# A GNN stack on one core: slots of sources found by a search, and the pass over all nodes split in two halves over seven stages

**Trace summary.** One profiled execution on the slowest core, in us unless ns is written; L12 is line 12 of the kernel. 1 busy time (PEld: TensorE's weight loads), 2 busy tenths in 40 slices (PEclk: granted clock), 3 DMA queues, 4 the chain that ended last, 5 costly groups with the idle time before them and its releaser, 6 DMA issues. The chain is left out here.

```text
span 3991.1 us, 48152 instructions
## 1 busy us (share of the span) xinstructions
PE 2817.7 (71%) x8712; PEld 1361.4 (34%) x8712; DVE 2972.5 (74%) x11144; ACT 2244.0 (56%) x7436; POOL 2538.4 (64%) x2318
## 2 busy tenths in 40 slices
PE   1565561554699983666677777888888599469997
PEld 1222220221244441444444443444444333134443
DVE  3444445666599986999899998999999433479997
ACT  0222220122488873999788886777777555224443
POOL 1777770566576752666677775777777477248887
PEclk7888875555799995888777778999999799689998
DMA  2999992777455553667655444555555255379996
GB/s 70 269 275 275 271 275 101 187 192 187 113 160 158 158 149 95 210 209 212 185 153 155 150 149 131 161 160 159 163 161 162 73 166 157 98 257 335 326 333 226
DMA packets 742417, 741.12 MB, mean 186 GB/s; under 512 B 98065, under 2 KB 530610, under 8 KB 742116
## 3 DMA queue, kind: packets, MB, share of 16 engines
q1 hardware_dynamic: 698212, 650.88, 53.1%
q0 software_dynamic: 43904, 87.17, 8.8%
HBM read 486.78 MB, written 254.11 MB: 186 GB/s over the span
## 5 line engine op out<-in xcount | busy, mean ns | idle before, releaser
L699 PE MATMUL Q<-WW,U3T 128*128 128x256 f32 x1568 | 503.1, 477 | 0.0
L765 POOL DMA_INDIRECT ARENA<-T,IDX x392 | 378.5, 966 | 126.2 <-issue 106.2
L589 POOL TENSOR_TENSOR X<-X,be2b 128x512 f32<-128x512 f32 x196 | 241.1, 1230 | 291.6 <-ACT UU L659 206.5
L699 PEld LDWEIGHTS Q<-WW,U3T 128*128 128x128 f32 x1568 | 351.1, 235 | 154.4 <-issue 99.8
L879 DVE TENSOR_TENSOR X<-X,c0b 128x512 f32<-128x512 f32 x196 | 136.1, 695 | 305.2 <-DMA X<-in_x_dram 302.7
L1532 POOL DMA_INDIRECT T<-ARENA,ENDN x196 | 198.3, 1012 | 206.9 <-DVE ARENA L1474 152.9
L626 ACT ACTIVATE U<-X,SMnm,SMr 128x128 f32<-128x128 f32 x784 | 320.7, 482 | 0.0
L974 PE MATMUL BK<-ARENA,CC 128*128 128x512 f32 x392 | 241.8, 702 | 87.1 <-ACT ARENA L914 87.1
L765 POOL DMA_INDIRECT ARENA<-in_x_dram,SRC x196 | 202.4, 1033 | 148.2 <-POOLq L98 78.0
L1705 PE MATMUL BK<-ARENA,W2T 128*128 128x512 f32 x392 | 225.6, 683 | 97.6 <-DVE ARENA L1823 97.6
L893 DVE BATCH_NORM_STATS2 STS<-ARENA 128x6 f32<-128x128 f32 x784 | 169.4, 278 | 166.7 <-DMA ARENA<-T,IDX 166.7
(11 more groups left out here) (262 smaller groups left out, 7873.8 us busy)
## 6 DMA issues: line engine op xcount, KB each, us to landing
ARENA<-AL SPq DMA_DIRECT2D x296, 256.0 KB
T<-X SPq DMA_DIRECT2D x196, 258.0 KB, 3.6
ARENA<-T SPq DMA_DIRECT2D x196, 258.0 KB, 3.2
X<-T SPq DMA_DIRECT2D x196, 258.0 KB, 3.9
T<-X SPq DMA_DIRECT2D x196, 256.0 KB, 3.3
X<-in_x_dram SPq DMA_DIRECT2D x195, 256.0 KB, 6.0
out_dram<-O SPq DMA_DIRECT2D x195, 256.0 KB, 3.0
T<-ARENA SPq DMA_DIRECT2D x98, 258.0 KB
```

The costliest lines, as they stand in the source:

```text
L589: pool.tensor_tensor(x, x, be2b[:, :].unsqueeze(1).broadcast_to([P, G, F]), ALU.add).then_inc(d_xb, 1)
L699: last = te.matmul(Q[:, g, :], U3T[s5 % 2][:, g * P:(g + 1) * P], WW3[:, :], start=False, stop=g % 2 == 1)
L765: pool.indirect_dma_start(out=SR[b][:, g, :], out_offset=None, in_=source, in_offset=bass.IndirectOffsetOnAxis(ap=index[:, c * G + g:c * G ...
```

**Old kernel.**

- median of 3 runs: 4007.14 us (4001.94 to 4011.14)
- profiled execution, its span: 3992.89 us, 3991.1 us
- DVE busy: 2972.5 us (74%)
- PE busy: 2817.7 us (71%)
- POOL busy: 2538.4 us (64%)
- ACT busy: 2244.0 us (56%)
- HBM read, written: 486.78 MB, 254.11 MB

**Reference program.**

```python
edge_index = jnp.stack([src, dst])
h = jnp.maximum(_layernorm(x, axis=-1), 0.0)
x = x + _L0_gnn_ref(h, edge_index, ...)      # GAT: softmax over the edges of a destination, elu(out + bias)
h = jnp.maximum(_layernorm(x, axis=-1), 0.0)
x = x + _L1_gnn_ref(h, edge_index, edge_attr_64, ...)   # GAT with edge features, zero where no edge ends
h = jnp.maximum(_layernorm(x, axis=-1), 0.0)
x = x + _L2_gnn_ref(h, edge_index, edge_type_8, ...)    # x2 = h + messages; layer norm of x2 with gamma, beta
h = jnp.maximum(_layernorm(x, axis=-1), 0.0)
x = x + _L3_gnn_ref(h, edge_index, ...)      # GAT with self loops; relu(layer norm) + h
```

**Change tried.** T2 loses its node rows: nothing of x is copied in a0, and nothing is scattered in c0. In their place a0 finds, for each edge, whether its source is the destination of some edge, and in which slot. Each of 128 partitions holds a block of 196 sorted destinations. A product with ones spreads the 512 sources of a chunk over the partitions, a compare marks the blocks that begin at or below each, and twelve products of the marks with the differences of neighbouring blocks bring, for each source, the right block into PSUM, where DVE counts (compare and sum) and ACT sums signs. A row of T2 or T3 that a source needs is then either the slot found or the row of the edge's own copy (in T2) or of the node (in T3).

The dense stream reads x itself. Its first half (x to x3, written to T3) and its second half (x3 read back from T3, to out) have own tables of steps over seven stages, and BY_POOL says in which stage POOL does which of four 128x512 operations; the others fall to DVE.

```diff
-    T2 = dram("T2", (EP + NDC * CH, F + 1))
+    T2 = dram("T2", (2 * EP, F))
...
+            load(blocks[0:P - 1, :], dst[0:(P - 1) * BLK].rearrange("(q j) -> q j", j=BLK))
+            load(blocks[P - 1:P, 0:E - (P - 1) * BLK], dst[(P - 1) * BLK:E].rearrange("(q j) -> q j", q=1))
+            load(blocks_before[1:P, :], dst[0:(P - 1) * BLK].rearrange("(q j) -> q j", j=BLK))
...
+            link(dve.tensor_copy(heads[:, :], fblocks[:, 0:1]))
+            link(dve.memset(heads[0:1, :], -1.0))
+            link(dve.tensor_tensor(steps_up[:, 0:BLK], fblocks, fbefore, ALU.subtract))
+            link(dve.memset(steps_up[:, BLK:BLK + 1], float(BLK)))
+            link(dve.memset(steps_up[0:1, BLK:BLK + 1], 0.0))
+            for part in range(3):
+                link(dve.tensor_copy(BLOCKS[:, part, :], steps_up))
+                if part < 2:
+                    link(dve.tensor_copy(steps_back, BLOCKS[:, part, :]))
+                    link(dve.tensor_tensor(steps_up, steps_up, steps_back, ALU.subtract))
...
-                sync_wait(sp, d_x3, d - 3)
-                sp.dma_start(X[s][:, :, :].rearrange("p g f -> p (g f)"),
-                             T2[bass.ds(d * CH + EP, CH), :].rearrange("(p g) f -> p (g f)", g=G)).then_inc(d_ld[s], 16)
...
+    STAGES = ("a0", "c0", "a1", "c1", "a2", "r", "a3")
+    FIRST_STEPS = dict(zip(STAGES, (41, 49, 41, 41, 18, 9, 0)))
+    SECOND_STEPS = dict(zip(STAGES, (0, 44, 10, 49, 44, 44, 9)))
+    BY_POOL = {"a0": (), "c0": ("c0", "xb", "g2", "xh"), "a1": ("xb", "xh"), "c1": ("xb", "g2", "xh"),
+               "a2": ("xb", "xh"), "r": ("xb", "xh"), "a3": ()}
+    assert sum(FIRST_STEPS.values()) == NDC + 3 and sum(SECOND_STEPS.values()) == NDC + 4
+    def steps(ph, c):
+        i = STAGES.index(ph)
+        spans = []
+        for table in (FIRST_STEPS, SECOND_STEPS):
+            begin = sum(table[p] for p in STAGES[:i])
+            spans.append(range(begin + table[ph] * c // NCH, begin + table[ph] * (c + 1) // NCH))
+        return list(itertools.zip_longest(*spans))
...
+    def at(t, lag):
+        return t is not None and 0 <= t - lag < NDC, (t or 0) - lag
...
+    def dense_sp(sp, ph, c):
+        for t1, t2 in steps(ph, c):
+            ok, d = at(t2, 4)
             if ok:
...
+                sp.wait_ge(e_out, d + 1)
+                rows = min(CH, N - d * CH)
+                sp.dma_start(out[d * CH:d * CH + rows, :].rearrange("(p g) f -> p g f", g=G),
+                             O[d % 3][0:rows // G, :, :]).then_inc(e_ost[d % 3], 16)
+            ok, d = at(t1, 3)
+            if ok:
+                sp.wait_ge(d_x3, d + 1)
+                sp.dma_start(T3[EP + d * CH:EP + (d + 1) * CH, :].rearrange("(p g) f -> p g f", g=G),
+                             UU[d % 4][:, :, :]).then_inc(d_x3st[d % 4], 16)
+            for lag in (0, -1) if t1 == 0 else (-1,):
+                ok, d = at(t1, lag)
+                if ok:
+                    at_least(sp, d_x3, d - 3)
+                    rows = min(CH, N - d * CH)
+                    sp.dma_start(X[d % 4][0:rows // G, :, :],
+                                 x[d * CH:d * CH + rows, :].rearrange("(p g) f -> p g f", g=G)).then_inc(d_ld[d % 4], 16)
+            for lag in (0, -1) if t2 == 0 else (-1,):
+                ok, d = at(t2, lag)
+                if ok:
+                    at_least(sp, e_xh, d - 3)
+                    sp.wait_ge(d_x3st[d % 4], (d // 4 + 1) * 16)
+                    sp.dma_start(X3[d % 4][:, :, :],
+                                 T3[EP + d * CH:EP + (d + 1) * CH, :].rearrange("(p g) f -> p g f", g=G)).then_inc(e_ld[d % 4], 16)
+    def first_bias(eng, d):
+        s = d % 4
+        eng.wait_ge(d_ld[s], (d // 4) * 16 + 16)
+        at_least(eng, d_x3st[s], (d // 4) * 16)
+        eng.tensor_tensor(UU[s][:, :, :], X[s][:, :, :], wide(c0b), ALU.add).then_inc(d_x1, 1)
+    def both_biases(eng, d):
+        eng.wait_ge(d_x1, d + 1)
+        eng.tensor_tensor(X[d % 4][:, :, :], X[d % 4][:, :, :], wide(cb2), ALU.add).then_inc(d_xb, 1)
+    def times_gamma(eng, d):
+        u = UU[d % 4][:, :, :]
+        eng.wait_ge(d_v, d + 1)
+        eng.tensor_tensor(u, u, wide(g2b), ALU.mult).then_inc(d_t, 1)
+    def plus_h(eng, d):
+        eng.wait_ge(e_u3, d + 1)
+        at_least(eng, e_ost[d % 3], (d // 3) * 16)
+        eng.tensor_tensor(O[d % 3][:, :, :], X3[d % 4][:, :, :], U3[d % 2][:, :, :], ALU.add).then_inc(e_xh, 1)
...
+            dve.scalar_tensor_tensor(O[n3 % 3][:, :, :], QF, 0.0, O[n3 % 3][:, :, :], ALU.max, ALU.add).then_inc(e_out, 1)
...
+    def dense_dve_x3(dve, ph, c):
+        for t1, t2 in steps(ph, c):
+            ok2, d2 = at(t1, 2)
+            if ok2:
+                if "g2" not in BY_POOL[ph]:
+                    times_gamma(dve, d2)
+                dve.wait_ge(d_t, d2 + 1)
+                dve.wait_ge(d_xb, d2 + 1)
+                dve.tensor_tensor(UU[d2 % 4][:, :, :], UU[d2 % 4][:, :, :], X[d2 % 4][:, :, :], ALU.add).then_inc(d_x3, 1)
+    def dense_pool(pool, ph, c):
+        for t1, t2 in steps(ph, c):
+            ok0, d0 = at(t1, 0)
+            ok2, d2 = at(t1, 2)
+            on2, n2 = at(t2, 2)
+            if ok0 and "c0" in BY_POOL[ph]:
+                first_bias(pool, d0)
+            if ok2 and "xb" in BY_POOL[ph]:
+                both_biases(pool, d2)
+            if on2 and "xh" in BY_POOL[ph]:
+                plus_h(pool, n2)
+            if ok2 and "g2" in BY_POOL[ph]:
+                times_gamma(pool, d2)
...
-                        for i in range(4):
-                            sync_wait(sp, x_add, c * 4 + (i + 1))
-                            sp.dma_start(T2[bass.ds((c * 4 + i) * CH + EP, CH), :].rearrange("(p g) f -> p (g f)", g=G),
-                                         X[i][:, :, :].rearrange("p g f -> p (g f)")).then_inc(x_st[i], 16)
...
+                def source_row(c):
+                    at_least(sp, spread_, c - 1)
+                    sp.dma_start(SRR[c % 2], SRB[:, c * CH:(c + 1) * CH]).then_inc(row_ld[c % 2], 16)
+                def source_store(c):
+                    sp.wait_ge(xs, c + 1)
+                    sp.dma_start(T2[EP + c * CH:EP + (c + 1) * CH, :].rearrange("(g p) f -> p g f", p=P), XS[c % 2]).then_inc(xs_st[c % 2], 16)
...
+                        dve.tensor_tensor(XS[b], SR[b][:, :, :], wide(c0b), ALU.add).then_inc(xs, 1)
...
+                def reach(c):
+                    dve.wait_ge(spread_, c + 1)
+                    at_least(dve, looked, c - 1)
+                    dve.tensor_scalar(REACHED[c % 2], BK[5][:, :], heads[:, 0:1], None, ALU.is_ge).then_inc(reached, 1)
+                def count(c):
+                    dve.wait_ge(looked, c + 1)
+                    at_least(dve, upto, c)
+                    for g in range(G):
+                        t = c * G + g
+                        dve.tensor_scalar(JUNK[0][g], Q[:, g, 0:BLK], SRCF[:, t:t + 1], 0.0, ALU.is_le, ALU.add,
+                                          accum_out=UPTO[:, t:t + 1])
+                    dve.tensor_copy(FROM[:, c * G:c * G + G], Q[:, :, BLK]).then_inc(upto, 1)
...
+                    link(dve.scalar_tensor_tensor(FOUND, UPTO, 2.0, SIDES, ALU.mult, ALU.subtract))
+                    link(dve.tensor_scalar(FOUND, FOUND, float(BLK), None, ALU.is_gt))
+                    link(dve.scalar_tensor_tensor(UPTO, UPTO, -1.0, FROM, ALU.add, ALU.add))
+                    dve.wait_ge(own, 1)
+                    for ints, other in ((IDX2, False), (IDX3, True)):
+                        if other:
+                            link(dve.tensor_scalar(OWN, SRCF[:, :], float(EP), None, ALU.add))
+                        else:
+                            link(dve.tensor_copy(OWN, OWNI.bitcast(I32)))
+                        link(dve.tensor_tensor(PLACE, UPTO, OWN, ALU.subtract))
+                        link(dve.tensor_tensor(PLACE, PLACE, FOUND, ALU.mult))
+                        link(dve.tensor_tensor(PLACE, PLACE, OWN, ALU.add))
+                        link(dve.tensor_copy(ints[:, :], PLACE))
...
+                def side(c):
+                    act.wait_ge(upto, c + 1)
+                    at_least(act, sides, c)
+                    for g in range(G):
+                        t = c * G + g
+                        last = act.activation(JUNK[1][g], Q[:, g, 0:BLK], ACT.Sign, bias=SRCF[:, t:t + 1], scale=-1.0,
+                                              accum_out=SIDES[:, t:t + 1])
+                    last.then_inc(sides, 1)
...
+                def spread_sources(c):
+                    te.wait_ge(row_ld[c % 2], c // 2 * 16 + 16)
+                    at_least(te, reached, c)
+                    te.matmul(BK[5][:, :], ones3[:, :], SRR[c % 2], start=True, stop=True).then_inc(spread_, 1)
+                def look_up(c):
+                    te.wait_ge(reached, c + 1)
+                    at_least(te, upto, c)
+                    at_least(te, sides, c)
+                    for g in range(G):
+                        for part in range(3):
```

(176 more changed lines are left out.)

517 lines of the change are left out of this document (163 added, 354 removed).

**After the run.** Change in run time: +11.3%.

The changed kernel took 4462.1 us (4448.2 to 4472.1, 4 runs) against 4009.1 us for the kernel before: 1.1126 times as long, with a 95% interval of 1.1087 to 1.1164. The profiled execution spans 4446.4 us.

What follows compares the result with a forecast made beforehand. The prediction took a0 and c0 as half idle, a0 held by the copy's transfers, and dense stages as bound by DVE. Stage changes of -60 +168 -92 +30 -85 -140 +38 +15 sum to -126 us: 3890 us, range 3800 to 3990.

Steps and rivals of the forecast that it cites:

- Work moved into c0 fills a half-idle stage: Dense work moves from a1, a2 and r; sized by DVE, c0 480 us for 312, c1 435 for 405, a2 350 for 435.
- The transfers of the copy bound a0: In a0 the copy of x kept transfers at 0.95 share; without it, search, dense steps and gathers take 470 us for 530.
- a1 380 for 472 us, r 600 for 740, a3 300: Stages a1, r with its tail, and a3 (nine second steps): 380 us for 472, 600 for 740, 300 for 262.
- The strongest way to slower: Fixed-order waits stretch a0 to 550, c0 to 560 us; a1, a2 stay near 430, 400: about 4140 us; slower 0.11.

**Why the prediction was wrong.**

The prediction was 3890 us (3800 to 3990), 0.86 for faster. The change took 4462 us. The main cause is the order of instructions around one PSUM buffer, Q, through which DVE, PE and ACT pass in turn: PE fills it with h3 @ W, ACT squares it and takes logs and exps, DVE scales it and makes the output rows, and then PE may fill it again. The change lengthened that ring. The scaled half of Q stays in Q until DVE has made the output rows (about 2.3 us later). DVE waits for ACT's last logs and exps at the head of its step, with the statistics after that wait and no longer ahead of it (1.6 us for those of u and x), and in c1 with the first bias there too (0.6 us). With the dense work placed nearly as before the change, c1 took 12.2 us a chunk against 8.2 in the kernel before. How the 4.0 us divide among these was not measured one by one. In c0 the edges' exp stands behind the ring as well, and a turn there took 14.5 us.

Three runs show the cause. Putting ACT's logs, exps and edge work ahead of the squares of Q, with no other change, gave 4114.9 us: 347 of the 453 us lost, about three quarters. Releasing Q at the scaling instead, by way of a tile in SBUF, gave 4247.4 us. Moving the two means ahead of the statistics in the kernel before, with the same instructions, cost 317 us (4321.3 against 4004.4), part of it as DVE operations that took longer beside POOL's.

Step by step:

- *Work moved into c0 fills a half-idle stage; DVE's busy time sets it (c0 480, c1 435, a2 350 us).* This is the step that failed. DVE's work was sized well: 481 us busy in 650 us of c0, for the 464 that its terms give (a2's terms give 292 us, and DVE was busy 293; the margin up to 350 was not worked out). But the stages took about 670, 570 and 475 us from start to end. The sum added up busy time per stage and checked for no cycle through a single buffer, though the code of the change has its two signs (not among the lines of the diff printed here): PE's wait went from the scaling to the output, and DVE's wait for r2 and r3, which ACT's exps bring, moved to the head. The kernel before was already close to its ring: in 350 us of its c1 DVE was busy 342, yet it had begun to wait for ACT's exp, in 14 of 43 steps (7.6 us), and PE waited 115 us for Q.
- *The transfers of the copy bound a0, so a0 falls from 530 to 470 us.* Wrong, and a miss of 119 us in itself. POOL bound a0: 8 gathers a chunk at 1.25 us each are 10 us, for 10.7 us that a chunk took before. The transfers' share of 0.95 and DVE's 303 us of waiting for x ran beside that. With the copy gone and only eight dense steps in it, a0 took 488 us over 48 chunks for 512. POOL's 366 of 495 us read as slack, but most of its idle time was 0.30 us before each gather. With 41 dense steps, as in the change, a0 took 571 us: 59 more than before where 60 less were forecast, and no less in the three runs that mended the ring and kept the dense work where the change puts it. DVE waited 107 us for ACT's scaling of u there, POOL 37 us for PE and 33 for DVE, and PE 186 us for ACT's sums in the search, which also pass through Q. Which of these sets the step stays open, as no run changed the order of a0. The forecast of 470 us was also above its own terms (423 us of DVE, 392 of gathers) by a margin that was not worked out.
- *a1 380 for 472 us, r 600 for 740, a3 300.* Right in direction: a1 took about 415 us, r about 630, a3 about 273.
- *The strongest way to slower: waits in fixed order stretch a0 to 550 and c0 to 560 us, 4140 us.* Waits in fixed order were the mechanism, but not with these sizes: c0 took about 670 us, and c1, which this path leaves at the forecast's 435, about 570. A chance of 0.11 for it was too low.

About 116 us are left when the ring is mended by order alone (4114.9 against 3999.0 for the kernel before of the same round). In the profiles, over 48 chunks each, c0 took 501 us for 282, c1 437 for 392 and a0 571 for 512; a1, a2 and r give back 66, 32 and 71, and the tail behind r about 40. DVE is full in c0 and c1. It is busy 3242 us for 2972 (the search, the biases of x that c1 takes up, the last add, which POOL did for 104 of 196 chunks before, and operations made longer beside POOL's), and the 24 us that a0 could give were not had. Taking the copy and the scatter out was worth 24 us in a0 and 65 in c0 where next to no dense work stood in them. With the dense work placed nearly as before and the ring undone, the time was still 4080.4 us against 4004.4: DVE was full in c1, a2 and r, with single instructions there at 1.3 to 1.8 us in place of 0.1 to 0.7. How much of the rest falls to each was not run by itself.

**What to carry to other kernels.**

Before work is moved into a stage by its busy shares, follow every buffer that exists once round its ring (who fills it, who releases it, what each engine does in between in its fixed order) and add up one turn: the step is the longer of that and the fullest engine. In an engine's order, put what waits for another engine as late as its users allow and what others wait for as early; here that alone was worth 347 us. Count the repeating gap before an instruction that is labelled issue as part of its price before a stage is called bound by transfers. And compare the mean of each instruction between stages before DVE's busy time is taken for its work.

**What was not expected of the hardware.**

- An indirect gather on POOL takes 0.94 us and has 0.30 us before it that no wait explains, so a row of them runs at one in 1.25 us.
- A 128x512 DVE operation with both inputs in SBUF took 1797 ns on average in c1 of the run that took the scaled half of Q out to SBUF, beside POOL's wide operations, and 686 with one input in PSUM. The changed kernel keeps this input in PSUM, and so holds that buffer longer.
- A small operation can pay as well: a 128x4 DVE tensor_scalar took 1327 ns on average in a2 of that run and 134 in c1.
- PE's part of the ring also grew: the matmuls of U3T into Q took 650 ns on average in c0 and 624 in c1 after, with mean granted clocks of 0.63 and 0.71 and PE busy 0.50 and 0.58 of the time, against 525 ns in c1 before with 0.84 and PE busy 0.67. With ACT's order alone changed they took 565 ns in c1, at 0.79. The longer step and the lower clock come together here; no run separates them.
